# First layer's front: order of the loads, the sum with the summary in TensorE's accumulators, fillers, the one-hot table in halves

## The edit

The loads come in the order x, context, the first columns of the layer's weights (W_in, b_in, decay), constants, the rest; the constant -0.5 is set by GpSimd instead of loaded. TensorE's fillers at the start multiply a tile of zeros. The rows enter TensorE's accumulators through an identity product, the summary is made once on four partitions (bank 4), copied by ScalarE, and added to the accumulators by a product with `picks`; VectorE takes statistics and x from the accumulators. The table `high_hot` is made in two halves, and the weights' scaling is moved behind it. The numbers and places of the fillers are changed: 16 to 18 at the start, 10 taken out, 12 added behind the value products, 28 to 24 ahead of the turns with another wait, 18 to 46 ahead of the counts.

```diff
--- before.py
+++ after.py
...
 CONST = [("ident", P), ("ones", P), ("before", P), ("iota_e", 32), ("iota_c", CAP), ("cos_q", S), ("sin_q", S),
-         ("cos_k", SC), ("sin_k", SC), ("head16", 8), ("pair", D), ("slot1", 1), ("tokpart", 1), ("minus_half", 16),
+         ("cos_k", SC), ("sin_k", SC), ("head16", 8), ("pair", D), ("slot1", 1), ("tokpart", 1),
          ("eighth", 1), ("in_eighth", 1)]
 CTXP = [("ctx", DC * CTX)]
-L0A = [("w_in", DC * D), ("w_out", DC * D), ("b_in", DC), ("b_out", D), ("gamma", D), ("beta", D), ("decay", 1),
+L0A = [("w_in", DC * D), ("b_in", DC), ("decay", 1), ("w_out", DC * D), ("b_out", D), ("gamma", D), ("beta", D),
        ("gate0", DC * E0), ("bias0", E0), ("gate1", DC * E1), ("gate3", DC * E3), ("bias3", E3)]
 L1K = [("kvc", DC * KVC), ("uk", H1 * KVC), ("uq", H1 * QC)]
...
@@ -571,8 +571,10 @@
 
 VALUES = dict(pe="vhead_made wo_made", a="vhead_copied")
 KEYS = dict(pe="fold_made keys_made", a="fold_copied")
-LAYER0 = dict(pe="kvc_made seq_made summary_made", v="keep_ready y_added x_added",
-              a="seq_copied gained")
+LAYER0 = dict(pe="kvc_made seq_made summary_made y_made", v="keep_ready x_added",
+              a="seq_copied gained summary_copied", g="warm_set picks_set")
+Y_BANKS = (1, 2, 3, 0)
+SUMMARY_BANK = 4
 
 
...
+        m.picks = k.sb("l0_picks", [B, B, P], scope=scope)
+        m.summary = k.sb("l0_summary", [B, D], scope=scope)
         m.y = k.sb("l0_y", [P, NT, D], scope=scope)
...
 
+def y_part(k, i):
+
+    return k.bank[Y_BANKS[i // TPB]][:, (i % TPB) * D:(i % TPB + 1) * D]
+
+
 def layer0_attention_tensor(k, m, s):
     pe, on, w = k.pe, k.on_pe, k.l0
     w_in = w["w_in"].rearrange("p (j e) -> p j e", j=DC)
     w_out = w["w_out"].rearrange("p (j e) -> p j e", j=DC)
     ctx = k.ctxt["ctx"].rearrange("p (j t) -> p j t", j=DC)
-    on.wait_ge(*k.const_in)
-    pass_time(k, k.bank[7], 16)
-    on.wait_ge(*k.l0_in)
+    on.wait_ge(*s["warm_set"].at(1))
+    for _ in range(18):
+        pe.matmul(k.bank[7][:, 0:P], m.warm[:], m.warm[:], start=True, stop=True)
     on.wait_ge(*k.ctx_in)
+    on.wait_ge(*k.l0_first_in)
     for i in range(DC):
         ins = products(pe, k.bank[0][:, i * CTX:(i + 1) * CTX], [(w_in[:, j, i * P:(i + 1) * P], ctx[:, j, :])
                                                                  for j in range(DC)])
     ins.then_inc(*s["seq_made"].one())
-    for b in range(B):
-        products(pe, k.bank[1 + b][:, 0:D], [(k.c["ones"][0:1, :], w["b_out"][0:1, :])], stop=False)
+    rows = rows_of(s)
+    on.wait_ge(*k.const_in)
+    for i in range(NT):
+        on.wait_ge(*rows[i][0])
+        if i // TPB == 3:
+            on.wait_ge(*s["seq_copied"].at(DC))
+        pe.matmul(y_part(k, i), k.c["ident"], k.rows[:, i, :], start=i % TPB == 0, stop=False, skip_group_check=True)
+    on.wait_ge(*k.l0_in)
+    summary = k.bank[SUMMARY_BANK][0:B, 0:D]
+    on.wait_ge(*s["picks_set"].at(1))
+    pe.matmul(summary, m.whole[:], w["b_out"][0:1, :], start=True, stop=False)
+    on.wait_ge(*s["keep_ready"].at(2))
+    for j in range(DC):
+        ins = pe.matmul(summary, m.mean_state[:, j, :], w_out[:, j, :], start=False, stop=j == DC - 1)
+    ins.then_inc(*s["summary_made"].one())
     layer1_compress_tensor(k, s)
-    pass_time(k, k.bank[7], 10)
-    on.wait_ge(*s["keep_ready"].at(2))
-    for b in range(B):
-        products(pe, k.bank[1 + b][:, 0:D], [(m.mean_wide[:, j * B + b, :], w_out[:, j, :]) for j in range(DC)],
-                 start=False).then_inc(*s["summary_made"].one())
-    layer1_values_tensor(k, s, [k.kvc_copied.at(1), s["y_added"].at(NT)])
+    on.wait_ge(*s["picks_set"].at(2))
+    on.wait_ge(*s["summary_copied"].at(1))
+    for i in range(NT):
+        pe.matmul(y_part(k, i), m.picks[:, i // TPB, :], m.summary[:], start=False, stop=True,
+                  skip_group_check=True).then_inc(*s["y_made"].one())
+    layer1_values_tensor(k, s, [k.kvc_copied.at(1), s["summary_copied"].at(1)])
+    on.wait_ge(*s["x_added"].at(NT))
+    pass_time(k, k.bank[0], 12)
 
 
 def layer0_attention_vector(k, m, s, s2):
     v, on, step, w = k.v, k.on_v, k.v_step, k.l0
+    for half in range(NT // HALF):
+        norm_stats_vector(k, s, half, k.x, k.x_ready)
     on.wait_ge(*k.keys_ready)
     on.wait_ge(*k.const_in)
-    normalise_vector(k, s, k.x, k.rows, k.x_ready)
+    for half in range(NT // HALF):
+        norm_rows_vector(k, s, half, k.x, k.rows)
     rows = rows_of(s)
 
     def add_beta(half):
@@ -632,7 +661,6 @@
             on.wait_ge(*r[0])
         v.tensor_tensor(k.x[:, part, :], k.x[:, part, :], under(w["beta"], HALF), ALU.add).then_inc(*step.one())
 
-    add_beta(0)
     on.wait_ge(*s["gained"].at(1))
     v.tensor_scalar(m.keeps[:], k.c["ones"][:, 0:SC], m.keep[:, 0:1], None, ALU.mult).then_inc(*s["keep_ready"].one())
     on.wait_ge(*s["keep_ready"].now())
@@ -644,20 +672,18 @@
     ins.then_inc(*step.one())
     on.wait_ge(*step.now())
     v.tensor_reduce(m.mean_state[:].rearrange("p j b -> p (j b)"),
-                    m.states[:].rearrange("p j (b t) -> p (j b) t", b=B), AX.X, ALU.add).then_inc(*step.one())
-    on.wait_ge(*step.now())
-    v.tensor_scalar(m.mean_wide[:], over(m.mean_state[:].rearrange("p j b -> p (j b)"), P), 1.0 / SC, None,
-                    ALU.mult).then_inc(*s["keep_ready"].one())
+                    m.states[:].rearrange("p j (b t) -> p (j b) t", b=B), AX.X, ALU.add).then_inc(
+        *s["keep_ready"].one())
+    on.wait_ge(*k.l0_in)
+    add_beta(0)
     add_beta(1)
-    y_ready = [[s["y_added"].at(i + 1)] for i in range(NT)]
     for half in range(NT // HALF):
-        for i in range(half * HALF, (half + 1) * HALF):
-            if i % TPB == 0:
-                on.wait_ge(*s["summary_made"].at(i // TPB + 1))
-            on.wait_ge(*rows[i][0])
-            v.tensor_tensor(m.y[:, i, :], k.rows[:, i, :], k.bank[1 + i // TPB][:, 0:D],
-                            ALU.add).then_inc(*s["y_added"].one())
-        norm_stats_vector(k, s2, half, m.y, y_ready)
+        tiles = range(half * HALF, (half + 1) * HALF)
+        for i in tiles:
+            on.wait_ge(*s["y_made"].at((i // TPB + 1) * TPB))
+            ins = v.bn_stats(k.moments[half].stats[:, i % HALF, :], y_part(k, i))
+        ins.then_inc(*step.one())
+        gathered_moments_vector(k, k.moments[half], HALF, s2["norm_var"])
     for half in range(NT // HALF):
         n = k.moments[half]
         on.wait_ge(*s2["norm_var"].at(2 * half + 2))
@@ -665,7 +691,7 @@
         on.wait_ge(*step.now())
         for c in range(HALF):
             i = half * HALF + c
-            v.scalar_tensor_tensor(m.y[:, i, :], m.y[:, i, :], n.minus[:, c:c + 1], w["gamma"], ALU.add,
+            v.scalar_tensor_tensor(m.y[:, i, :], y_part(k, i), n.minus[:, c:c + 1], w["gamma"], ALU.add,
                                    ALU.mult).then_inc(*step.one())
             on.wait_ge(*step.now())
             v.scalar_tensor_tensor(k.x[:, i, :], m.y[:, i, :], n.rstd[:, c:c + 1], k.x[:, i, :], ALU.mult,
@@ -674,28 +700,36 @@
 
 def layer0_attention_scalar(k, m, s):
     a, on, w = k.a, k.on_a, k.l0
-    on.wait_ge(*k.const_in)
-    on.wait_ge(*k.l0_in)
+    on.wait_ge(*k.l0_first_in)
     a.activation(m.keep[:], w["decay"], ACT.Sigmoid).then_inc(*s["gained"].one())
-    normalise_scalar(k, s, k.x, k.rows, k.x_ready)
+    norm_rows_scalar(k, s, 0, k.x, k.rows, k.x_ready)
     on.wait_ge(*s["seq_made"].at(1))
     for i in range(DC):
         a.activation(m.seq[:, i, :], k.bank[0][:, i * CTX:(i + 1) * CTX], ACT.Identity,
                      bias=w["b_in"][:, i:i + 1]).then_inc(*s["seq_copied"].one())
+    norm_rows_scalar(k, s, 1, k.x, k.rows, k.x_ready)
+    on.wait_ge(*s["summary_made"].at(1))
+    a.activation(m.summary[:], k.bank[SUMMARY_BANK][0:B, 0:D], ACT.Copy, scale=1.0 / SC).then_inc(
+        *s["summary_copied"].one())
     layer1_compress_scalar(k, s)
     layer1_values_scalar(k, s)
 
 
 def layer0_attention_pool(k, m, s, s2):
     g, on, step, w = k.g, k.on_g, k.g_step, k.l0
-    on.wait_ge(*k.const_in)
+    g.memset(m.warm[:], 0.0).then_inc(*s["warm_set"].one())
+    g.memset(k.minus_half[:], -0.5).then_inc(*step.one())
+    g.memset(m.whole[:], float(SC)).then_inc(*s["picks_set"].one())
+    on.wait_ge(*step.now())
     k.g.iota(k.keys[:], [[1, SC]], base=0, channel_multiplier=0,
              allow_small_or_imprecise_dtypes=True).then_inc(*k.keys_ready_signal.one())
     normalise_pool(k, s, k.x, k.rows, k.x_ready)
+    on.wait_ge(*k.const_in)
+    g.tensor_copy(m.picks[:], over(k.c["ident"][0:B, 0:B], P)).then_inc(*s["picks_set"].one())
     for half in range(NT // HALF):
         n = k.moments[half]
         on.wait_ge(*s2["norm_var"].at(2 * half + 1))
-        g.tensor_tensor(n.rstd[:], n.var[:], k.c["minus_half"][:, 0:HALF], ALU.pow).then_inc(*s2["norm_rstd"].one())
+        g.tensor_tensor(n.rstd[:], n.var[:], k.minus_half[:, 0:HALF], ALU.pow).then_inc(*s2["norm_rstd"].one())
 
 
 ROOT_GAIN = 0.375
@@ -907,9 +941,8 @@
 
```

(68 more changed lines are left out.)

## The program it belongs to

```python
# x: 4 x 256 x 256, kv: 4 x 64 x 256
x = x + _L0_xattn_ref(_layernorm(x), ctx, decay, W_in, b_in, W_out, b_out, gamma, beta)
x = x + _L0_ffn_ref(_layernorm(x), gate_w, bias, ...)
...
def _L0_xattn_ref(Z, kv, decay, W_in, b_in, W_out, b_out, gamma, beta):
    K = sigmoid(decay)
    x = einsum('btd,ed->bte', kv, W_in) + b_in
    states = scan(lambda s, xt: K * s + xt)              # over the 64 steps
    proj = einsum('btd,ed->bte', states, W_out) + b_out
    summary = mean(proj, axis=1, keepdims=True)
    y = Z + summary
    return (y - mean(y)) / sqrt(var(y) + eps) * gamma + beta
...
def _L0_ffn_ref(x, gate_w, bias, ...):                   # E = 32 experts, K = 6, CAP = 96
    scores = sqrt(softplus(h @ gate_w.T))
    _, topk_idx = top_k(scores + bias, K)
    topk_w = 1.5 * scores[topk_idx] / sum(scores[topk_idx])
    pos = cumsum(onehot(topk_idx)) - 1                   # the place of a token in its expert
    # a token with pos < CAP goes through its expert
```

## Where the time went without the edit

| | us |
|---|---|
| median of 3 runs | 1112.18 (1110.41 to 1116.48) |
| profiled execution, its own time | 1112.79 |
| its span in the profile | 1111.5 |
| TensorE busy | 957.1 (86%) |
| VectorE busy | 741.4 (67%) |
| ScalarE busy | 638.1 (57%) |
| GpSimd busy | 519.1 (47%) |
| mean granted clock of TensorE | 0.946 |

### Profiler output for the unedited kernel

The page is one execution under the profiler, slowest core; times in us unless marked ns, Lnnn a source line. Parts: engine busy times, 40 slices in busy tenths (PEclk is TensorE's granted clock), DMA queues, the critical chain, the costliest instruction groups (busy, mean ns, idle before and its releaser), DMA issues.

```text
span 1111.5 us, 18121 instructions
## 1 busy us (share of the span) xinstructions
PE 957.1 (86%) x5833; PEld 789.9 (71%) x5833; DVE 741.4 (67%) x1996; ACT 638.1 (57%) x1816; POOL 519.1 (47%) x579
## 2 busy tenths in 40 slices
PE   6986972889985967599999999999999899996897
PEld 5764651565874856588898888888987677785785
DVE  6652222766663458789898888888887697756344
ACT  2743531020341528589898889989888663642353
POOL 2424774445542553245555555544543163535253
PEclk9898996999997989899999999999999999987899
DMA  9515987600034851020202020201000080006764
GB/s 390 172 33 153 224 211 175 181 1 0 1 138 153 289 190 38 1 63 1 63 1 63 2 62 2 63 22 42 25 1 1 10 262 2 1 8 226 234 241 161
DMA packets 57326, 108.57 MB, mean 98 GB/s; under 512 B 13648, under 2 KB 35280, under 8 KB 55312
## 3 DMA queue, kind: packets, MB, share of 16 engines
q1 hardware_dynamic: 47984, 89.42, 24.7%
q0 software_dynamic: 9248, 18.00, 6.3%
HBM read 78.67 MB, written 27.42 MB: 95 GB/s over the span
## 4 chain that ended last, share of the span: by engine, by line
PE 46%; DVE 19%; ACT 15%; issue 8%; POOL 5%; DMA 4%; another core or an unknown queue 3%; SPq 1%; DVEq 0%; ACTq 0%; POOLq 0%
PE bank L201 22%; PE bank L210 8%; ACT a_p L3069 4%; ACT a_p L3077 3%; PE bank L1338 2%; PE bank L2619 2%; DMA sum<-f_ys,f_index 2%; ACT a_qt L3052 2%; PE bank L1872 2%; DVE a_qn L2828 2%; DVE stats L240 1%; PE bank L2669 1%; ACT a_p L3019 1%; DVE a_top L2852 1%
## 5 line engine op out<-in xcount | busy, mean ns | idle before, releaser
L3196 POOL TENSOR_TENSOR a_p<-a_p,a_tot 128x128 f32<-128x128 f32 x64 | 50.7, 811 | 182.0 <-DVE a_tot L2800 182.0
L201 PE MATMUL bank<-a_w_high,a_in 128*128 128x256 f32 x384 | 99.1, 296 | 13.6 <-ACT a_p L3077 5.0
L210 PE MATMUL bank<-const 128*128 128x128 f32 x433 | 62.6, 304 | 43.2 <-DVE x L1111 21.5
L201 PE MATMUL bank<-a_w_low,a_in 128*128 128x256 f32 x384 | 94.7, 284 | 0.0
L210 PEld LDWEIGHTS bank<-const 128*128 128x128 f32 x433 | 56.8, 159 | 47.7 <-DVE x L1111 21.9
L201 PEld LDWEIGHTS bank<-a_w_high,a_in 128*128 128x128 f32 x384 | 73.9, 192 | 16.0 <-ACT a_kx L3046 5.3
L3069 ACT ACTIVATE a_p<-bank,a_top 128x256 f32<-128x256 f32 x128 | 59.2, 478 | 30.9 <-DVE a_top L2852 28.5
L201 PEld LDWEIGHTS bank<-a_w_low,a_in 128*128 128x128 f32 x384 | 74.1, 193 | 0.0
L2852 DVE TENSOR_REDUCE a_top<-bank 128x2 f32<-128x512 f32 (+1 forms) x96 | 57.2, 602 | 20.2 <-PE bank L2619 15.6
L2011 DVE SCALAR_TENSOR_TENSOR f_swi_inner<-bank,f_swi_gated 128x128 f32<-128x128 f32 x78 | 22.5, 291 | 71.4 <-ACT f_swi_gated L1118 68.5
L201 PE MATMUL bank<-cols,a_kv 128*128 128x256 f32 x256 | 61.9, 384 | 3.5 <-ACT a_kv L2992 3.5
(11 more groups left out here) (442 smaller groups left out, 3020.3 us busy)
## 6 DMA issues: line engine op xcount, KB each, us to landing
experts<-in_experts SPq DMA_DIRECT2D x49, 384.0 KB
f_expert<-in_experts SPq DMA_DIRECT2D x31, 384.0 KB
third_shelf<-in_groups SPq DMA_DIRECT2D x8, 1024.0 KB
f_got<-f_xs SPq DMA_DIRECT2D x10, 516.0 KB, 7.5
third_shelf<-in_groups SPq DMA_DIRECT2D x8, 512.0 KB
f_got<-f_ys SPq DMA_DIRECT2D x8, 512.0 KB, 5.0
f_xs<-blank_zero SPq DMA_DIRECT2D x1, 3999.0 KB, 22.1
l_expert<-in_experts SPq DMA_DIRECT2D x10, 384.0 KB
```

Source lines behind the costliest of these rows:

```text
L201: ins = pe.matmul(out, lhs, rhs, start=start and n == 0, stop=stop and n == len(pairs) - 1, skip_group_check=shared)
L210: ins = k.pe.transpose(o, i, ident[0:i.shape[0], 0:i.shape[0]])
L3196: g_.tensor_tensor(cross_probs(m, ti), cross_probs(m, ti), over(m.tot[n % 2][:, first:first + HPG], SC), ALU.mult).then_inc(*s["cross_weig ...
```

## Expected

VectorE's and TensorE's queues were taken to set the end of the first layer's front, TensorE becoming the later; 3.1 + 1.4 + 1.6 = 6.1 us, from 1112.2 to about 1106.3 us, range 1100.5 to 1112.5.

## Measured

The kernel now needs 0.66% more time.

| | before | after |
|---|---|---|
| median of 37 runs each, us | 1113.79 (1103.10 to 1123.63) | 1120.38 (1112.63 to 1134.91) |
| ratio to before | | 1.0066 (95% interval 1.0049 to 1.0084) |
| profiled execution, us | 1112.79 | 1122.21 |
| its span, us | 1111.5 | 1120.1 |
| mean granted clock in it | 0.946 | 0.932 |

A forecast was written before the change was run, and what follows sets the result against it.

The forecast's parts named there:

- first term: First layer's front, up to TensorE's turns: earlier mean state and values from 20.8 us bring the turns 3.1 us earlier.
- way to no gain: TensorE's early work: new gaps bring half clock into value products or 46 fillers, costing 3 to 6 us; time stays 1112.
- second term: Behind the turns: gate and keys at full clock, the mask ending the wait instead of TensorE; 0.8 plus about 0.6 us.
- third term: Counts ahead of the indices: start no earlier, but at full clock 3.48 us become about 1.9, gaining 1.6 us.

## Afterwards

### Why the prediction was wrong

**The main cause of the slowdown is TensorE at half clock (1.2 GHz) from 19.4 to about 46.7 us.** It makes the second layer's value products take 24.5 us instead of 13.4, and puts the turns of the second norm's rows at 50.7 us instead of 41.4. The half clock is brought by the eight new products that add the summary to the accumulators, which use 4 of TensorE's 128 rows and themselves take 5.1 us instead of 3.7. With zeros in the other 124 rows and nothing else of moment changed, the clock stayed at 1.00 there, the value products took 13.4 us, the turns started at 38.3, and the kernel took 1106.38 us (0.9965 of before, interval 0.9932 to 0.9999) instead of 1120.38 (1.0066 of before, 1.0049 to 1.0084). Eight such 4-row products put into the kernel before, where nothing reads them, made it 1.36% slower (1127.03 us); the same eight on 128 rows left it at 1.0002.

**The step that failed** is the first term of the sum, the time up to the turns, which were to come 3.1 us earlier and came 9.3 us later. It put the value products at 13.4 us, carried over from the trace of before, and the eight y products at full clock, on the thought that the clock would be granted as it had been as long as TensorE was kept busy. The row used was right for its clock of 1.00 and became 24.5 us at 0.50. All else in that term was near: the mean state begins at 14.15 instead of 17.47 us (3.3 earlier, 3.5 forecast), VectorE's rows are ready near 37.2 (36 forecast), and with the clock kept by 128 rows the values start at 20.93 (20.8) and the turns at 38.27 (38.3). That kernel also measured near the forecast time, 1106.38 us for 1106.3, though its gain against the kernel before beside it was 0.35% (0.01% to 0.68%) and not the 0.55% forecast. (1112.2 less the forecast gain of 6.1 is 1106.1; the 0.2 us changes nothing.)

**The way to no gain that was named** had the half clock in the value products, but for another reason, gaps in TensorE's early work, and at too low a price, 3 to 6 us. With the gaps filled (2.99 us busy of 3.00 between 9 and 12 us) the kernel took 1120.36 us, and the half clock stood from 21.7 to 45.6 us: the gaps are not what brings this half clock. (In one trace of another kernel with the same gaps a half clock of 3.5 us did follow them, and it was over before the y products began.) The price at the turns was 12.4 us against the kernel with 128 rows (50.69 - 38.27). How the 3 to 6 us were arrived at was not said; they fit a half clock as long as the longest in the front of the kernel before, from 46.2 to 53.1 us:

```profile
46.20:53.10 6.90, 6.90 (x40) 0.51 1.02 354
```

The half clock of the changed kernel lasted 27 us, since each value head's first product works on 64 rows: with those padded to 128 rows the half clock was over after some 3.5 us and the time was 1110.54 us (0.9992 of before).

**The second and third terms**, the gains behind the turns, came in size. From the turns to the indices it is 28.0 us instead of 31.0; 3.0 had been forecast. The second term was 1.4 us up to the products on the mask, from gate and keys at full clock; 1.2 us came. Its mechanism was partly wrong. The mask was to end the wait in place of TensorE, but it was ready at 69.10 us and TensorE's own queue reached it at 69.25. And of the 2.5 us that the keys saved at full clock (2.85 us instead of 5.38) only 0.45 reached the next products, as these waited 2.01 us for ScalarE's copies. The thought behind it, that the keys ran at half clock because TensorE had been idle ahead of the turns, is not borne out either. In the kernel with 128-row y products they had a half clock from 44.2 to 47.6 us though TensorE had not been idle since 12.0. That they ran at full clock in the changed kernel is thus not explained. The third term was 1.6 us from the counts; 1.9 came, with the counts at 1.80 us instead of 3.49. That the sum is so near, 3.06 us for 3.0, is in part luck. These terms give back a third of the 9.3 us lost, and the 6.2 us left at the indices are near the 6.6 us of the whole. In the other kernels of this case the difference at the indices and that of the whole are up to some 4 us apart, so this agreement says little by itself.

**The chances** gave 0.07 to a slower kernel. What had been seen was that idle time precedes low clock. What was not asked is what else in the change is new to TensorE: products on 4 rows, eight in a row, followed by 13 us of work of which a third of the products is on 64 rows.

On the page "TensorE: Matmul & The Clock Gate" of the Trainium skill (Part 1: The HAM clock gate) the gate follows "how busy the PE has been recently", and the half clock comes with an idle window. In the changed kernel's trace TensorE is busy for 2.10 of 2.10 us before the fall and for 20.90 of 20.90 behind it, at half clock: a busy engine by the profile wasn't enough here, and the measurement decides.

### What to carry to other kernels

Before a wide product is replaced by one on a few rows, look at what TensorE does behind it: the saving of a shorter preparation can be paid with a half clock in work that was never touched. Padding the shared dimension with zeros to 128 rows cost no time in these runs (eight products of 256 columns: 3.72 us on 4 rows at full clock, in the kernel with the gaps filled, and 3.72 us on 128), so it is a cheap thing to try. It kept the clock through the value products, though not through the keys behind them. And a duration from a trace holds for the clock of its row only: read the granted clock beside each row that carries a sum, and give the half-clock price a place in the range.

### What the runs showed of the hardware

- Eight products on 4 of 128 rows brought the half clock to a TensorE that the profile shows as 100% busy: at 19.4 us, about 2 us into them, in the changed kernel, and near the end of them (22.5 and 25.7 us) or 0.7 us behind it (21.7 us) in the others. The same products on 128 rows didn't, in the changed kernel and in the kernel before.
- The same value products, a third of them on 64 rows, ran at 1.00 when they began at full clock (13.4 us) and stayed at 0.50 when they began at half clock (24.5 us). By themselves they did not bring the half clock (three traces), and they did not end it (three traces). With their 64-row products padded to 128 rows it ended after 3.4 us.
- The half clock also came to a TensorE without idle time and without 4-row products. In the kernel with 128-row y products it stood from 44.2 to 47.6 us, behind 3.7 us of gate products on 128 rows with 32 columns; the same gate products were followed by no half clock in the changed kernel. What decides it is not shown.
- Idle time was followed by it too: 3.3 us idle ahead of the counts, and the counts at 0.50, in the kernel before (3.48 us). In the changed kernel the fillers close that gap and the counts take 1.95 us.
- Four products on a single row (1.99 us, from 13.36 us) stand in the kernel before, and the clock stayed at 1.00.
- Products by a stationary tile of 4 columns (the summary, 1.03 us) and of 64 columns (1.08 us) stand in the kernel with 128-row y products too, and the clock there stayed at 1.00 ahead of the values. How many rows are enough was not tried.
